# Padding the two halves of split FFN weights apart in SBUF, with a shorter edge in front of split x

## The edit

In each partition `wi` and `wo` hold four pieces of 1,024 columns (4,096 bytes): two units, each with a high and a low part. Each piece gets 32 columns (128 bytes) of padding behind it in `wi` and 16 columns (64 bytes) in `wo`, so that pieces begin 4,224 and 4,160 bytes apart in place of 4,096. The padding is never read. As a unit is then no longer one contiguous run in a partition, its DMAs move two runs of 4,096 bytes in place of one of 8,192. The unused columns in front of each row of `xg_hi_all` and `xg_lo_all` go from 128 to 96, so the rows are 2,432 bytes apart in place of 2,560, and the data begin 384 bytes into a row in place of 512. Tensors declared behind these move by the difference. No matmul is added, taken away or moved in the program.

```diff
-EDGE = 128
+EDGE = 96
+WI_PAD = 32
+WO_PAD = 16
...
-        wi = sb("wi", [P, 2, 2, CT * UF], F32R)
-        wo = sb("wo", [P, 2, 2, UT * E], F32R)
+        wi = sb("wi", [P, 2, 2, CT * UF + WI_PAD], F32R)[:, :, :, 0:CT * UF]
+        wo = sb("wo", [P, 2, 2, UT * E + WO_PAD], F32R)[:, :, :, 0:UT * E]
...
-                sp.dma_start(kept_place(split_wi, u), f32(wi[:, u % 2, :, :]).rearrange("p s f -> p (s f)"))\
+                sp.dma_start(kept_place(split_wi, u).rearrange("p (s f) -> p s f", s=2), f32(wi[:, u % 2, :, :]))\
                     .then_inc(wi_kept[u % 2], 16)
...
-                sp.dma_start(f32(wi[:, buf, :, :]).rearrange("p s f -> p (s f)"), source).then_inc(wi_landed[buf], 16)
+                sp.dma_start(f32(wi[:, buf, :, :]), source.rearrange("p (s f) -> p s f", s=2)).then_inc(wi_landed[buf], 16)
```

More of the change, by code:

```diff
@@ L513, in keep_wo @@
                 sp.wait_ge(wo_ready, u + 1)
-                sp.dma_start(kept_place(split_wo, u), f32(wo[:, u % 2, :, :]).rearrange("p s f -> p (s f)"))\
+                sp.dma_start(kept_place(split_wo, u).rearrange("p (s f) -> p s f", s=2), f32(wo[:, u % 2, :, :]))\
                     .then_inc(wo_kept[u % 2], 16)
@@ L543, in load_wo @@
                 sp.wait_ge(down_done, (count - 1) * UT)
-                sp.dma_start(f32(wo[:, buf, :, :]).rearrange("p s f -> p (s f)"), source).then_inc(wo_landed[buf], 16)
+                sp.dma_start(f32(wo[:, buf, :, :]), source.rearrange("p (s f) -> p s f", s=2)).then_inc(wo_landed[buf], 16)
             def load_again_wi(half):
```

## The program it belongs to

```python
s0 = relu(x @ share_wi[0]) @ share_wo[0]        # likewise s1, s2; wi is 256 x 1024, wo 1024 x 256
out_a = relu(x @ expert_wi[type]) @ expert_wo[type]
out_b = relu(x @ expert_wi[type + 1]) @ expert_wo[type + 1]
expert_out = out_a * wa + out_b * wb
out = expert_out * g[:, 0] + s0 * g[:, 1] + s1 * g[:, 2] + s2 * g[:, 3]
x = x + out
```

## The kernel as it stood

| what | value |
|---|---|
| median time of 2 runs | 1045.24 us |
| span of the profiled execution | 1044.1 us |
| TensorE matmuls (PE) busy | 1036.7 us, 99% of the span |
| TensorE weight loads (PEld) busy | 861.1 us, 82% |
| VectorE (DVE) busy | 756.8 us, 72% |
| ScalarE (ACT) busy | 405.0 us, 39% |
| granted TensorE clock in 40 slices | 9 tenths or more in every one |
| share of PE in the chain that ended last | 96% |
| DMA loads of a `wi` unit, issue to landing | 4.8 us (median of 70, 1024 KB each) |

### Profiler output for the unedited kernel

How to read it: one execution, slowest core, us unless ns; L and a number is a source line. 1 busy time by engine, 2 the same in 40 slices (tenths; PEclk the granted TensorE clock), 3 DMA queues, 4 the chain that set the end, 5 groups by cost and what they waited for, 6 DMA issues and landing times.

```text
span 1044.1 us, 12751 instructions
## 1 busy us (share of the span) xinstructions
PE 1036.7 (99%) x4850; PEld 861.1 (82%) x4850; DVE 756.8 (72%) x1260; ACT 405.0 (39%) x663; POOL 16.3 (2%) x26
## 2 busy tenths in 40 slices
PE   8999999999999999999999999999999999999998
PEld 5688888888888888888888888888888888888898
DVE  6989977799547986389764996559955599545236
ACT  8654555423443234422344223433334432423232
POOL 1200000000000000000000000000000000000000
PEclk9999999999999999999999999999999999999999
DMA  5388999786354754466544664546645465355582
GB/s 213 121 313 275 312 356 356 282 324 240 131 192 167 257 181 162 162 238 210 197 164 163 231 235 152 185 162 242 208 154 201 163 235 204 146 201 191 203 323 90
DMA packets 38302, 223.02 MB, mean 214 GB/s; under 512 B 4514, under 2 KB 5282, under 8 KB 16610
## 3 DMA queue, kind: packets, MB, share of 16 engines
q1 hardware_dynamic: 35938, 209.63, 56.1%
q0 software_dynamic: 2304, 12.58, 3.2%
HBM read 188.51 MB, written 33.69 MB: 213 GB/s over the span
## 4 chain that ended last, share of the span: by engine, by line
PE 96%; DMA 2%; DVE 2%; issue 0%; SPq 0%; ACT 0%; DVEq 0%
PE ps_up L665 14%; PE ps_up L695 14%; PE ps_up L696 14%; PE ps_down L737 14%; PE ps_down L741 14%; PE ps_down L738 14%; PE ps_aux L658 2%; PE ps_aux L659 2%; PE ps_aux L660 2%; DMA wi<-split_wi 1%; DVE y L1633 1%; PE ps_aux L837 1%; PE ps_aux L834 1%; PE ps_aux L833 1%; PE ps_aux L822 1%; PE ps_aux L818 1%
## 5 line engine op out<-in xcount | busy, mean ns | idle before, releaser
L1065 ACT ACTIVATE hid_hi<-ps_up 128x512 fp32r<-128x512 f32 (+1 forms) x336 | 193.5, 576 | 507.8 <-PE ps_up L665 507.6
L1306 DVE SCALAR_TENSOR_TENSOR hid_lo<-ps_up,hid_hi 128x512 fp32r<-128x512 f32 (+1 forms) x336 | 220.1, 658 | 228.9 <-ACT hid_hi L1065 227.5
L695 PE MATMUL ps_up<-x_hi_all,wi 128*128 128x512 f32 (+1 forms) x660 | 250.8, 382 | 0.4 <-DMA wi<-split_wi 0.4
L696 PE MATMUL ps_up<-x_hi_all,wi 128*128 128x512 f32 (+1 forms) x660 | 249.9, 380 | 0.0
L737 PE MATMUL ps_down<-hid_hi,wo 128*128 128x512 f32 (+1 forms) x640 | 245.3, 384 | 0.1
L738 PE MATMUL ps_down<-hid_hi,wo 128*128 128x512 f32 (+1 forms) x640 | 245.1, 384 | 0.0
L665 PE MATMUL ps_up<-x_lo_all,wi 128*128 128x512 f32 (+1 forms) x660 | 197.4, 380 | 0.2 <-DVE x_lo_all L1297 0.2
L741 PE MATMUL ps_down<-hid_lo,wo 128*128 128x512 f32 (+1 forms) x640 | 193.9, 384 | 0.0
L695 PEld LDWEIGHTS ps_up<-x_hi_all,wi 128*128 128x128 f32 x660 | 124.1, 188 | 24.1 <-DMA wi<-split_wi 0.8
L696 PEld LDWEIGHTS ps_up<-x_hi_all,wi 128*128 128x128 f32 x660 | 124.1, 188 | 23.0
L665 PEld LDWEIGHTS ps_up<-x_lo_all,wi 128*128 128x128 f32 x660 | 122.0, 188 | 24.3 <-DVE x_lo_all L1297 0.4
(11 more groups left out here) (248 smaller groups left out, 855.1 us busy)
## 6 DMA issues: line engine op xcount, KB each, us to landing
wi<-split_wi SPq DMA_DIRECT2D x70, 1024.0 KB, 4.8
wo<-split_wo SPq DMA_DIRECT2D x70, 1024.0 KB, 4.9
modb<-mod_scratch SPq DMA_DIRECT2D x28, 512.0 KB, 4.6
split_wi<-wi SPq DMA_DIRECT2D x10, 1024.0 KB, 7.3
split_wo<-wo SPq DMA_DIRECT2D x10, 1024.0 KB, 7.6
xt<-in_x SPq DMA_DIRECT2D x8, 512.0 KB, 5.8
split_wi<-ex POOLq DMA_DIRECT2D x4, 1024.0 KB, 8.6
split_wo<-ex POOLq DMA_DIRECT2D x4, 1024.0 KB, 6.0
```

The lines of the kernel that those rows point to most:

```text
L695: pe.matmul(ps, w_hi, x2_hi[:, parity, c, tokens], start=c == 0, stop=False)
L696: pe.matmul(ps, w_lo, x2_hi[:, parity, c, tokens], start=False, stop=False)
L1065: act.activation(hid_hi[:, k % NU, tokens], ps_up[k % NU][:, tokens], ACT.Relu).then_inc(hid_hi_ready, 1)
L1306: dve.scalar_tensor_tensor(hid_lo[:, k % NU, tokens], ps_up[k % NU][:, tokens], 0.0, f32(hid_hi[:, k % NU, tokens]), ALU.max, ALU.subtract ...
```

## Timing with the edit

Run time went up by 1.5%.

The kernel became slower: 1060.98 us against 1045.24 us, a ratio of 1.0152 (95% interval 1.0123 to 1.0182), 15.7 us more. The forecast was 1042 us in a range of 1031 to 1048, so the time lies outside the range, though within the 2% that had a chance of 0.87.

The account below looks back on a forecast made before the run. The prediction took TensorE to bound the kernel, through matmul pace or its waits. From 1045.2 us it took 3 us for moved weight addresses, with waits put at 0 to 1 us, giving about 1042 us, range 1031 to 1048.

Parts of the forecast that it names:

- The bound: TensorE, 99% busy with 96% of the chain that ended last: only matmul pace or TensorE waits can move the time.
- The fixed part: In each FFN matmul, 13.3 ns of 226.7 don't depend on columns: 52 us over some 3,900, the most to win back.
- The term for moved weight addresses: In the FFN matmuls, a partial gain of some 3 us as likeliest, a mean over mostly nothing.
- The test that it rested on: Three 256-column matmuls with weights from tensors elsewhere still start 120 ns apart, evidence against an address collision; called weak.
- slower case: Shifted later tensors collide with weight reads: 5 ns on 3,900 matmuls, 20 us, giving 1065 us; chance of over 2% slower 0.04.
- The waits: TensorE waiting for weight loads, whose DMAs move twice as many pieces of half the size: 0 to 1 us.

## Afterwards

### Why the prediction was wrong

**The main cause.** The padding put the four pieces of `wi` on two different bytes of a 256-byte line and those of `wo` on four, where all had stood on the same byte as the data streams. TensorE reads weight blocks while it streams data, as the weight loads' 863.3 us beside the matmuls' 1052.8 us in a span of 1059.7 us show, and with float32r these two reads cost least, at 512 columns, where both begin on the same byte by 256, as the runs here placed them. In a run of matmuls alone, with no other engine at work, the time from start to start was 226.7 ns on the same byte and 228.9 to 233.4 ns at 64, 128 and 192 bytes off. In the kernel the FFN matmuls of 512 columns went from a mean of 227.3 ns to 231.5 ns, 4.2 ns over 3,636 of them, 15.4 us of the 15.7 us lost. The kernel shows the same pattern inside a slot: the first four matmuls of an up half take blocks 0 and 128 bytes off in turn and had medians of 230 to 234 ns, beside 233.3 ns for that mixture alone, and the fifth, where blocks 0 bytes off follow each other, had 227 ns. The padding with the FFN data streams on their old byte by 512 took 1060.61 us; padding by 256 bytes in place of 128 and 64 took 1045.77 us. That the two reads collide inside SBUF or TensorE is the plain reading of this, but no run looked inside: shown is the dependence on addresses. Data moved away from unmoved weights cost time as well: with the shorter edge in front of split x alone, the pace of the 276 matmuls that read it went from 229.0 to 231.6 ns. No run moved both together by less than 256 bytes, so that the difference decides, and not the byte of each for itself, is not shown.

**The bound: right.** The prediction held that only the pace of matmuls or a wait of TensorE could move the time. TensorE stayed 99% busy, and the pace moved it.

**The fixed part and its sign: the step that failed.** The prediction split 226.7 ns into 213.3 ns for 512 columns and 13.3 ns that are fixed, and took the 13.3 ns as what moved weight addresses might give back, a partial gain of 3 us being likeliest. The two paces came back when matmuls ran alone, 226.7 and 119.9 ns at 512 and 256 columns on the same byte, but that 13.3 ns are a fixed part is not shown: 64 bytes off, 233.4 and 117.8 ns would give 2.2 ns by the same subtraction. And at 512 columns none of the eight offsets went under 226.7 ns. The layout before already stood at the best of the offsets tried, so a move by 64 or 128 bytes could only add. That the padded pieces would leave the byte which they shared with the data had no term of its own. The term for moved weight addresses was not a gain of 3 us but a loss of 15.4.

**The test that it rested on: void.** It read three matmuls on weights in other tensors, still 120 ns apart, as a sign that addresses don't matter, and added that those addresses might fall on the same byte. They did: all of them began 128 bytes past a multiple of 512. The comparison held the one thing constant that mattered. It was also made at 256 columns, where the order turns round: alone, matmuls off the byte took 113.5 to 118.7 ns there and on it 119.9. The test was called weak, and yet the range ended at 1048 us, far under the 1065 us of the prediction's own slower case. A sign of the loss lay in the same trace of before. In the opening, matmuls read a copy of split x whose two rows begin 64 and 128 bytes off the weights' byte, some of them one token (4 bytes) earlier. Two of their groups stand at 395 and 393 ns where those that read `ct` stand at 389:

```profile
L817 PE MATMUL ps_aux<-ct_hi,wc_hi 128*128 128x512 f32 x28 | 10.9, 389 | 0.0
...
L659 PE MATMUL ps_aux<-x_lo_all,wc_hi 128*128 128x512 f32 x12 | 4.7, 395 | 0.0
L660 PE MATMUL ps_aux<-x_hi_all,wc_lo 128*128 128x512 f32 x12 | 4.7, 393 | 0.0
```

**The slower case: price near, cause other.** The prediction's way to be slower was a collision that costs 5 ns on 3,900 matmuls, 20 us, brought by the shift of later tensors. The measured 4.2 ns on 3,636 is close to it, by luck. The shift of those tensors against the weights had no part: 256 unused bytes put between the weights and everything behind them gave 1045.41 us.

**The waits: right.** For weight loads that land later, in more and smaller pieces, the prediction put 0 to 1 us. TensorE waited 0.5 us for the loads of `wi` in place of 0.4, and with runs of 4,096 bytes in place of 8,192 and nothing else changed the kernel took 1045.1 us.

**The rule that this case goes against.** The Trainium skill, page TensorE: Matmul & The Clock Gate, section Step-by-step: what each phase is for, holds that the array's two SBUF read ports let the next weights load without taking bandwidth from the running matmul. By that rule a move of the weights should leave the pace as it was. The trace disagrees: with matmuls alone on float32r 226.7 ns became 228.9 to 233.4 ns by the address of the weights. The measurement decides here.

### What to carry to other kernels

Where TensorE streams 512 columns of float32r and loads a new weight block for each matmul, look at the addresses, not only at the tile shapes: keep data and weight blocks on the same remainder by 256 bytes, and let every pad or edge be a multiple of 256. At 256 columns the order was the other way round, so there it has to be measured anew. The loss shows in no wait and no idle time, only in the time from one matmul's start to the next one's, or in 397 ns where 389 stood. And before a row counts as evidence that an address doesn't matter, find out whether the address differs in it at all.

### What the runs showed of the hardware

- At 512 columns, float32r, with a new weight block for each matmul, the pace against the offset of the weights from the data repeats after 256 bytes: 226.7, 233.4, 232.5, 228.9 ns at 0, 64, 128 and 192 bytes. When only every second block is off, 128 bytes cost the most, 233.3 ns.
- At 256 columns the order turns round: the same byte is the slowest at 119.9 ns, the other offsets take 113.5 to 118.7, and 320 bytes (113.5) differs from 64 (117.8), so a period of 256 doesn't hold there. The narrow FFN matmuls of the last sequence fit this: their median went from 120 to 119 ns over 407 records. That gained nothing in sum, 50.7 us in place of 50.5.
- In a sequence of blocks on several bytes the pace of one matmul isn't given by its own offset alone. After the change the fifth of the six down matmuls of a slot, whose weights stand on the same byte as those of the sixth, took a mean of 227.6 ns with the first unit of `wo` (0 bytes from the data by a 256-byte line) and 237.3 ns with the second (128 bytes), more than any series of the matmuls alone. How the losses of neighbours add up was not worked out.
